# Attention products in another order, and image pairs loaded in six pieces

**Profile.** The page is one execution under the profiler, slowest core; times in us unless marked ns, Lnnn a source line. Parts: engine busy times, 40 slices in busy tenths (PEclk is TensorE's granted clock), DMA queues, the critical chain, the costliest instruction groups (busy, mean ns, idle before and its releaser), DMA issues. The chain is left out here.

```text
span 2399.4 us, 48594 instructions
## 1 busy us (share of the span) xinstructions
PE 2162.2 (90%) x14772; PEld 2087.8 (87%) x14772; DVE 1587.8 (66%) x4304; ACT 1095.3 (46%) x2873; POOL 1553.9 (65%) x2294
## 2 busy tenths in 40 slices
PE   4999899899999999999999649999999999999960
PEld 3899898899999999999998549999999999999960
DVE  4577666677777777777777536666666666666646
ACT  2344344444444444444444225454545445454537
POOL 3347566576767676666666557777777777777743
PEclk9999999999999999999999769999999999999985
DMA  5546657556566555555553133201010101001338
GB/s 151 129 126 125 130 116 128 119 114 154 115 150 127 141 139 131 143 123 143 122 135 81 40 110 64 45 6 26 2 28 3 27 3 26 2 2 24 64 69 284
DMA packets 208912, 219.69 MB, mean 92 GB/s; under 512 B 88403, under 2 KB 184914, under 8 KB 203664
## 3 DMA queue, kind: packets, MB, share of 16 engines
q1 hardware_dynamic: 133072, 146.55, 25.5%
q10 hardware_dynamic: 21440, 56.77, 9.0%
q0 software_dynamic: 54272, 14.76, 5.0%
HBM read 152.91 MB, written 95.25 MB: 103 GB/s over the span
## 5 line engine op out<-in xcount | busy, mean ns | idle before, releaser
L1074 POOL DMA_INDIRECT x_tokens<-yout,e_entry x240 | 381.6, 1590 | 179.1 <-DVE yout L1221 132.3
L638 PE MATMUL Y<-p,vp 128*102 128x198 f32 x1536 | 409.8, 352 | 17.2 <-ACT ysb L480 9.7
L441 POOL DMA_INDIRECT expert_lists<-entry,slot x256 | 286.1, 1118 | 54.1 <-issue 54.1
L1236 DVE TENSOR_TENSOR a<-UP,gate 128x384 f32<-128x384 f32 x320 | 178.5, 558 | 210.2 <-ACT gate L1188 171.0
L1143 PE MATMUL Y<-w,a_hi 128*128 128x384 f32 x960 | 305.6, 355 | 2.0 <-DVE a_lo L1226 2.0
L485 ACT ACTIVATE p<-ST 128x396 f32<-128x396 f32 x384 | 191.1, 498 | 245.6 <-PE ST L617 231.7
L1054 POOL DMA_INDIRECT rows<-x_wide,e_entry x240 | 250.1, 1042 | 77.3 <-issue 72.4
L407 POOL TENSOR_TENSOR x_lo<-x,x_hi 128x396 fp32r<-128x396 f32 x192 | 212.1, 1106 | 129.5 <-ACT x_hi L463 127.4
L141 POOL TENSOR_TENSOR word_p<-word_p 1x1 f32<-1x1 f32 x416 | 93.8, 225 | 303.5 <-ACT p L487 293.9
L1188 ACT ACTIVATE gate<-GT 128x384 f32<-128x384 f32 x320 | 157.6, 492 | 288.6 <-PE UP L1130 271.2
L640 PEld LDWEIGHTS Y<-p,vp 70*102 70x102 f32 x1536 | 263.1, 172 | 1.0
(11 more groups left out here) (182 smaller groups left out, 6326.5 us busy)
## 6 DMA issues: line engine op xcount, KB each, us to landing
x<-in_xt ACTq DMA_DIRECT2D x30, 1188.0 KB
q<-qk_features SPq DMA_DIRECT2D x384, 74.2 KB
k<-qk_features SPq DMA_DIRECT2D x192, 148.5 KB
qk_features<-qk_hi SPq DMA_DIRECT2D x96, 198.0 KB
qk_features<-qk_lo SPq DMA_DIRECT2D x96, 198.0 KB
e_raw<-in_wexp SPq DMA_DIRECT2D x8, 1408.0 KB, 6.7
rb<-rd ACTq DMA_DIRECT2D x128, 74.2 KB
t_x<-x_tokens SPq DMA_DIRECT2D x16, 576.0 KB, 5.4
```

Source lines behind the costliest of these rows:

```text
L441: pool.indirect_dma_start(d["lists"][:, :], bass.IndirectOffsetOnAxis(ap=slot[o][0:REAL[t], t, c:c + 1], axis=0), entry[o][0:REAL[t], t, c ...
L638: pe.matmul(Y[0:VW1, 0:TI], v0, p32[b][:, hh, 0:TI], start=(h % 6 == 0), stop=False)
L1074: pool.indirect_dma_start(d["x1"][:, :], row_of(cc, t), yout[q][:], None, bounds_check=N - 1, oob_is_err=False, compute_op=ALU.add)\
L1236: dve.tensor_tensor(a32[m % 2][:], UP[m % 2][:, 0:TILE3], gate[m % 2][:], ALU.mult)\
```

**Starting point.**

- time, median of 3 runs: 2393.1 us
- lowest run: 2388.56 us
- the profiled execution's own time: 2401.21 us
- its span: 2399.4 us
- granted TensorE clock, mean: 0.959
- TensorE busy over the span: 2162.2 us (90%)
- TensorE busy from 100 to 400 us: 280.54 us of 300
- from 400 to 700 us: 288.22 us of 300
- from 700 to 1000 us: 294.23 us of 300
- from 1000 to 1300 us: 292.33 us of 300
- granted clock in these four stretches: 0.98, 0.98, 1.00, 1.00
- ScalarE busy over the span: 1095.3 us (46%)
- attention steps in the whole kernel: 384

**Task.**

```python
h = concat([cls, patches(x / 255) @ W + b]) + pos_emb          # 64 x 197 x 192
q, k, v = split(h @ w_attn + b_attn)                           # 12 heads of 16
att = where(causal, q @ k.T / sqrt(16), -inf)
y = softmax(att) @ v
h = layernorm(h + y @ w_proj + b_proj)
h = layernorm(h + moe(h))                                      # top 2 of 8 experts
```

**Change tried.** On TensorE, the first of the two turned products of a step is issued, then the first of the scores, and only then the second turned product; the scores then go on with the 128-row part ahead of the 70-row part for each head, and the two mask products change places. The wait for the maxima of the step before (s_m) thus stands ahead of the second turned product. In the product with the values, the long product (198 columns) and the short one (70 columns) of each head no longer alternate: the two short ones stand together, after the first long one where a group of heads opens and ahead of both long ones elsewhere. The number and the sizes of the products are as before. The image pair is transferred in six pieces of 198 KB, each as soon as its part of x is free: in steps 2 to 7 of a body, where one transfer of 1188 KB stood in step 8. ScalarE still waits for all six before it rounds the first.

```diff
--- before.py
+++ after.py
@@ -324,12 +324,14 @@
         def _(sp):
             sp.dma_start(wtok, d["wtok"]).then_inc(s_w, 16)
             sp.dma_start(raw, d["raw"]).then_inc(s_w, 16)
-            sp.dma_start(x[:], d["xt"][0]).then_inc(s_x, 16)
+            for t in range(KT):
+                sp.dma_start(x[:, t], d["xt"][0][:, t]).then_inc(s_x, 16)
             sp.dma_start(wp[0:CH, :, E:], d["wp"]).then_inc(s_w, 16)
             for dst, name in loads:
                 sp.dma_start(dst[:], d[name]).then_inc(s_w, 16)
-            sp.wait_ge(s_xlo, KT)
-            sp.dma_start(x[:], d["xt"][1]).then_inc(s_x, 16)
+            for t in range(KT):
+                sp.wait_ge(s_xlo, t + 1)
+                sp.dma_start(x[:, t], d["xt"][1][:, t]).then_inc(s_x, 16)
 
             def store_qk(g, par, t):
 
@@ -462,7 +464,7 @@
             def x_round(p, t):
                 act.activation(x_hi[:, t], x[:, t], ACT.Copy).then_inc(s_xhi, 1)
 
-            act.wait_ge(s_x, 16)
+            act.wait_ge(s_x, 16 * KT)
             for t in range(KT):
                 x_round(0, t)
 
@@ -555,12 +557,12 @@
                     if s < KT and "E" in stages:
                         if s == 0:
                             act.wait_ge(s_ef, (i + 1) * 2)
-                            act.wait_ge(s_x, (i + 2) * 16)
+                            act.wait_ge(s_x, (i + 2) * (KT * 16))
                         x_round(i + 1, s)
-                    if s == 8 and "E" in stages and (not isinstance(i, int) or i + 2 < NPAIR):
-
-                        act.wait_ge(s_xlo, (i + 2) * KT)
-                        act.dma_start(x[:], d["xt"][i + 2]).then_inc(s_x, 16)
+                    if 2 <= s < KT + 2 and "E" in stages and (not isinstance(i, int) or i + 2 < NPAIR):
+                        t = s - 2
+                        act.wait_ge(s_xlo, (i + 1) * KT + (t + 1))
+                        act.dma_start(x[:, t], d["xt"][i + 2][:, t]).then_inc(s_x, 16)
             run_bodies(act, body)
             act.wait_ge(s_clear, 16)
 
@@ -609,55 +611,83 @@
                 for k0 in range(0, KT, 2):
                     embed(0, ft, k0)
 
-            def turned_scores(im, j, qt, kt):
+            def turned_first(im, j, qt, kt):
 
                 rows = slice(0, ROWS_QK + 1)
                 pe.matmul(ST[0][:, 0:TP], kt[rows, im, j, 0:P], qt[rows, im, :, j, :],
                           start=True, stop=True)
-                return pe.matmul(ST[1][0:T1, 0:2 * T1], kt[rows, im, j, P:TI], qt[rows, im, :, j, P:TI],
-                                 start=True, stop=True)
-
-            def scores(im, j, qt, kt):
+
+            def turned_second(im, j, qt, kt):
+
+                rows = slice(0, ROWS_QK + 1)
+                pe.matmul(ST[1][0:T1, 0:2 * T1], kt[rows, im, j, P:TI], qt[rows, im, :, j, P:TI],
+                          start=True, stop=True).then_inc(s_st, 1)
+
+            def scores_first(im, j, b, qt, kt):
 
                 rows = slice(0, ROWS_QK)
-                for b in range(2):
-                    pe.matmul(S[1][0:T1, b * TI:(b + 1) * TI], qt[rows, im, b, j, P:TI],
-                              kt[rows, im, j, :], start=(b == 0), stop=False)
-                    pe.matmul(S[0][:, b * P:(b + 1) * P], qt[rows, im, b, j, 0:P],
-                              kt[rows, im, j, 0:P], start=(b == 0), stop=False)
-                pe.matmul(S[0][:, 0:2 * P], identb, repeat(maskb, 2), start=False, stop=True)
+                pe.matmul(S[0][:, b * P:(b + 1) * P], qt[rows, im, b, j, 0:P],
+                          kt[rows, im, j, 0:P], start=(b == 0), stop=False)
+
+            def scores_second(im, j, b, qt, kt):
+
+                rows = slice(0, ROWS_QK)
+                pe.matmul(S[1][0:T1, b * TI:(b + 1) * TI], qt[rows, im, b, j, P:TI],
+                          kt[rows, im, j, :], start=(b == 0), stop=False)
+
+            def mask_scores():
+
                 own = S[1][0:T1, 0:TP].rearrange("p (h c) -> p h c", h=2)[:, :, P:TI]
-                return pe.matmul(own, identb[0:T1, 0:T1], repeat(maskb[0:T1, 0:T1], 2), start=False, stop=True)
+                pe.matmul(own, identb[0:T1, 0:T1], repeat(maskb[0:T1, 0:T1], 2), start=False, stop=True)
+                pe.matmul(S[0][:, 0:2 * P], identb, repeat(maskb, 2), start=False, stop=True).then_inc(s_s, 1)
 
             def values(im, j, b):
 
-                for hh in range(2):
-                    h = 2 * j + hh
+                heads = [(hh, 2 * j + hh) for hh in range(2)]
+                opens = j % 3 == 0
+
+                def first_keys(hh, h, start, stop):
                     v0 = vp[im][:, h * VW1:(h + 1) * VW1]
+                    return pe.matmul(Y[0:VW1, 0:TI], v0, p32[b][:, hh, 0:TI], start=start, stop=stop)
+
+                def last_keys(hh, h):
                     v1 = vp[im][0:T1, (NH + h) * VW1:(NH + h + 1) * VW1]
-                    pe.matmul(Y[0:VW1, 0:TI], v0, p32[b][:, hh, 0:TI],
-                              start=(h % 6 == 0), stop=False)
-                    mm = pe.matmul(Y[0:VW1, P:TI], v1, p32[b][0:T1, hh, TI:TI + T1],
-                                   start=False, stop=(h % 6 == 5))
-                return mm
+                    pe.matmul(Y[0:VW1, P:TI], v1, p32[b][0:T1, hh, TI:TI + T1], start=False, stop=False)
+
+                if opens:
+                    first_keys(*heads[0], True, False)
+                for hh, h in heads:
+                    last_keys(hh, h)
+                if not opens:
+                    first_keys(*heads[0], False, False)
+                first_keys(*heads[1], False, j % 3 == 2).then_inc(s_pv, 1)
 
             def body(i, turn, par, stages):
                 g = body_at(i)
                 for s in range(STEPS):
                     n = (i - 1) * STEPS + s
-                    if is_step(n - LAG):
-                        im, j, back = score_step(s)
+                    turned, scored = is_step(n - LAG), 2 in stages
+                    if turned:
+                        tim, tj, back = score_step(s)
                         pr = parity(par, back)
-                        if j == 0:
-                            pe.wait_ge(s_nmd[im], (i - back + 1) * 16)
+                        if tj == 0:
+                            pe.wait_ge(s_nmd[tim], (i - back + 1) * 16)
                         wait(pe, s_exp, n - LAG)
-                        turned_scores(im, j, q[pr], k[pr]).then_inc(s_st, 1)
-                    if 2 in stages:
+                        turned_first(tim, tj, q[pr], k[pr])
+                    if scored:
+                        im, j, qs, ks = s // 6, s % 6, q[1 - par], k[1 - par]
                         if s % 6 == 0:
                             pe.wait_ge(s_qset, 5)
                             pe.wait_ge(s_qkr[s // 6][1 - par], (turn + par) * (QR * 16))
                         wait(pe, s_m, n)
-                        scores(s // 6, s % 6, q[1 - par], k[1 - par]).then_inc(s_s, 1)
+                        scores_first(im, j, 0, qs, ks)
+                    if turned:
+                        turned_second(tim, tj, q[pr], k[pr])
+                    if scored:
+                        scores_second(im, j, 0, qs, ks)
+                        scores_first(im, j, 1, qs, ks)
+                        scores_second(im, j, 1, qs, ks)
+                        mask_scores()
                     if is_step(n - LAG_PV):
                         im, j, back = value_step(s)
                         m = n - LAG_PV
@@ -667,7 +697,7 @@
                             pe.wait_ge(s_vset, 2)
                             pe.wait_ge(s_vc, (i - back) * 4 + (2 * im + 2))
                         pe.wait_ge(s_mask, m * 2 + 2)
-                        values(im, j, (s + 1) % 3).then_inc(s_pv, 1)
+                        values(im, j, (s + 1) % 3)
                     for name in g.pieces(s):
                         b = g.bank[name]
                         if name[:2] == "MX":
```

**Outcome.** New time over old: 0.988, so faster.

The changed kernel takes 2366.41 us (median; 2360.62 to 2374.51), against 2393.1 us before: the ratio is 0.988, with a 95% interval of 0.9856 to 0.9904. That is 28.7 us less (23 to 34 by the interval). The prediction had 2389 us with a range of 2368 to 2410, so its direction was right and its size was not.

A forecast was written before the change was run, and what follows sets the result against it. TensorE was taken as the bound through the attention block, busy 94 to 98%. Value products +6, scores -8, held-back products +3, q and k spreads -3, x waits -3, issues +1 took 2393 to 2389 us, range 2368 to 2410.

The forecast's parts named there:

- Part of the longest waits may be late spreads of q and k, 3 us gained: TensorE's waits for the maxima, longest 4.0 us: part may be q and k spreads crowded by the earlier x transfer; 3 us gained.
- ScalarE's waits for x near the start, 3 us gained: ScalarE waited for x 4.0 us in all, twice, near the start; pieces issued earlier take most away, 3 us gained.
- Five more issues a body cost 1 us: Transfers: five more issues of 0.35 us a body on an engine busy 46% of the time; 1 us lost.
- Value products lose 0 to 15 us, taken as 6: Value products: short ones together make a step 1.00 to 1.04 us, against 1.00; over 384 steps 0 to 15 us lost.
- Scores gain 0.02 us a step, 8 us: Scores: weights of the first score product and second mask load behind other products; 0.02 us a step, 8 us gained.
- Products held back by the wait cost 3 us: Second turned product, now behind TensorE's wait for the maxima, costs up to about 0.06 us each time; 3 us lost.
- The strongest way to slower: Adjacent short value products expose weight loads in full and held-back turned products delay exp: 0.05 us a step, 2412 us.

**Why the prediction had the direction right and the size wrong.**

**The main cause.** The kernel got 28.7 us faster (ratio 0.988) by two gains of like size, which add up. With only the transfer of the image pairs changed, six pieces at steps 2 to 7 in place of one at step 8, the kernel took 2379.3 us against 2395.99, 16 us less (11 to 22); with only the order of the products changed it took 2383.64 us, 13 us less (8 to 18).

The larger gain is a wait that went away. The one transfer of 1188 KB was issued 0.66 us ahead of the spread of the softmax reciprocals, on the same queue. VectorE waited 40.7 us for such spreads in 16 places, 32 us of it for those behind x; it gave the maxima late, and TensorE waited for the maxima. Moving the one transfer one step, behind the spread, with nothing else changed, cut VectorE's wait to 13.5 us and gave a ratio of 0.99 (0.9853 to 0.9946); issuing six pieces ahead of the spread raised it to 78.1 us and cost 54 us. So what gains is that little of x stands right ahead of the spread on the queue, not that x comes in pieces. The Trainium skill, "DMA: Bandwidth & Descriptors", section "Queues, rings and completion order", says that each DMA engine takes descriptors of one queue's ring in order; by that rule a small transfer behind a large one on its queue is reached after it, and the trace agrees: in the body of the 4.9 us wait the first packet of the spread started 10.0 us after its issue; the median is 5.2 us behind x and 1.4 us for spreads without x ahead.

The smaller gain is closer packing: a body of the loop without such waits took 39.44 us before and 39.12 us with the new order alone.

**The split of the forecast.** It had 1 us lost for the order of the products (6 for the value products, 3 for products held back, 8 gained at the scores) and 5 us gained for the transfer. Measured were 13 and 16 us gained. So the order was forecast with the wrong sign and missed by 14 us, and the transfer was missed by 11 us. That the sum of 4 us gained had the right direction says little.

**"Part of the longest waits may be late spreads of q and k, 3 us gained": the first step that failed.** The prediction saw TensorE's 30.5 us of waits for the maxima in 42 places, the longest 4.0 us, saw that the x transfer might crowd another, and then named the wrong one and put 3 us on it. The landings of q and k were in time in those bodies, more than 4 us ahead of their use. The wait was VectorE's, for the reciprocals, and the transfer change as a whole measured 16 us. The view that would have told it is the waits of the engine that TensorE waited for: VectorE's list has the spread of the reciprocals with up to 4.9 us a time. The prediction stopped at TensorE's own list. A late spread of k there was, but only at the start, ahead of the window that was read: 9.2 us before and 5.5 us after.

**A cost of such a wait that was left out.** Behind some of the waits the granted clock fell to half of full speed (1.2 in place of 2.4 GHz) for 3.4 to 6.8 us at a time; between 250 and 300 us it was 0.93 on average before and 1.00 after. So there a wait of 4 us cost more than 4 us. How much of the gain this is stays open: from 60 to 1300 us both profiled executions spent 27 us at half speed.

**"ScalarE's waits for x near the start, 3 us gained": the size was luck.** These waits (4.0 us in all) are gone, but TensorE did not wait on them: it started its last embedding products at 48.13 us in both kernels. The 3.5 us by which the first scores came earlier (58.0 against 61.5 us) are the shorter wait for the first spread of k.

**"Five more issues a body cost 1 us": right in that it is small.** ScalarE was busy for 46% of the span before and after, and the undisturbed body with the pieces alone took 39.53 us against 39.44, which is 3 us over 32 bodies.

**"Value products lose 0 to 15 us, taken as 6": the second step that failed.** Two short products (70 columns) side by side were priced at 0.16 us each and two long ones (198 columns) at 0.36. Each is two passes in the trace. A long product starts its second pass 196 ns after its first behind a short product, and 168 ns behind a long one; in two steps out of three the second long one now stands behind a long one. The value products of a body fell from 12.22 to 11.68 us with that part alone, but the products behind them rose from 16.14 to 16.57 us: the first feature product held back its successor 264 ns behind a short pass and 322 ns behind a long one (medians). The body stayed at 39.42 us and the time at a ratio of 0.9984 (0.9955 to 1.0012). So the loss of 6 us was none, and the local price had the wrong sign.

**"Scores gain 0.02 us a step, 8 us": right, a little small.** With the order of the scores alone, 0.76 us lie between the first turned product and the first value product where there were 0.79, and the second pass of the first value product, now behind a 256-column mask product and not a 140-column one, follows 0.03 us sooner (0.33 us to the next product in place of 0.36). That alone makes 0.06 us a step or 0.7 us a body; the undisturbed body fell by 0.34 us (39.44 to 39.10), 11 us over 32 bodies. Much of the rest went into waits: from 600 to 1200 us, some 15 bodies, TensorE waited 7.0 us for the maxima and 2.6 us for the exp, where it had waited 3.8 and 0.7 us. In time this kernel was 3 us faster with an interval from 10 us faster to 3 us slower, so the 11 us rest on the bodies of one trace. The Trainium skill, "TensorE: Matmul & The Clock Gate", section "LDWEIGHTS (loading the stationary operand)", says that a weight load goes by the number of its columns and not of its rows. The trace agrees: from 400 to 1300 us a load of 102 columns took 170 ns on average with 128 rows and with 70 rows, and at 96 rows a load of 128 columns took 193 ns and one of 70 columns 142 ns.

**"Products held back by the wait cost 3 us": not measured alone.** The second turned product now stands behind the wait for the maxima. What this costs is within the waits just named.

**The strongest way to slower** (short products side by side and turned products held back by the wait, 2412 us) did not come. TensorE's waits for the exp rose only from 1.7 to 5.4 us, from 60 to 1330 us.

The sum with the measured terms: 2393 - 16 for the transfer - 13 for the order gives 2364, against 2366.4 measured.

**What to carry to other kernels.**

Before a large prefetch is placed, look at what small transfer is issued next on the same queue and who waits for it; putting the prefetch one step behind that transfer was worth 1% here (0.5 to 1.5% by the interval), with one character of the source. Where TensorE waits for an engine, read that engine's own waits as well: TensorE waited for VectorE, VectorE for a transfer, and the transfer for its neighbour on ScalarE's queue. Start such a list at the start of the span: the one late spread of k stood ahead of the window that was read. A gain that a reordering shows inside one group of products is real only if the distance over the whole body shrinks too.

**What was not expected.**

- Six transfers of 198 KB issued together cost 54 us more than one of 1188 KB at the same place (ratio 1.0226), with VectorE waiting in 28 places in place of 16. The spread of the reciprocals behind them landed no later after its own issue, 7.8 us in both (median); it was issued later.
- The same pattern of issues disturbed only the first third of the attention block: up to pair 12 the bodies took 39 to 46 us, and behind it 39.4 us each. Packets of the queue for q and k took 90 ns on average from 250 to 400 us and 67 ns from 900 to 1050 us, so transfers were slower early on: the spread behind x landed 9.8 us after its issue from 190 to 551 us and 6.5 us behind 600 us (medians), and VectorE comes to it after some 9 us. Why they were slower is open.
